# A decoder kernel on one core: half of the attention probabilities turned by plain products with the identity instead of transposes

## The chip, the cores and the metric

The kernel runs on one core of a Trainium2 chip. The number that counts is the device time of one execution in microseconds (us); lower is better. Three runs of the kernel before gave 627.24, 627.5 and 630.34 us, so its median is 627.5. The trace shown here comes from one more execution, taken by the profiler, which took 626.73 us.

## What is computed

Two decoder layers in float32 over 16 sequences of 64 tokens with 128 features:

```
x = LN(x + L0_attn(x))               # causal attention, 16 heads of 8, rotary positions
x = LN(x + L0_xattn(x, ctx))         # keys: 64 of the context, then 64 of x itself; 16 heads of 8
x = LN(x + L0_ffn(x))                # mixture of 8 experts, best 2 of each token, silu
x = LN(x + L1_attn(x))               # a state-space layer: convolution, gates, a scan over time
x = LN(x + L1_xattn(ctx, x, mask))   # 8 heads of 16, keys and values straight from the context
x = LN(x + L1_ffn(x))                # attention with 16 heads of 8, then best 1 of 8 experts, gelu
```

Each attention is `softmax(Q K^T * scale) V`, in four of the six steps. Softmax subtracts the row's maximum, takes the exponential, and the division by the row's sum is done at the end (the sum is an extra column of V that holds ones).

## The kernel before, in words

The 16 sequences are cut into two streams of 8 sequences (512 tokens), stream 0 and stream 1. Both run the same program of small steps, and each engine interleaves the steps of the two streams by a written string of turns (`PE_TURNS`, `ACT_TURNS`, `DVE_TURNS`, `POOL_TURNS`, `SP_TURNS`): the order of all instructions of an engine is fixed, and semaphores make an engine wait. Each stream has four of the eight PSUM banks, `W[s]` (`banks` in the trace).

Attention goes by super-tiles. One super-tile fills the stream's four banks with scores and is then handled as two tiles of 128 x 1024 numbers, c = 0 (banks 0 and 1) and c = 1 (banks 2 and 3). A tile passes these steps:

1. TensorE makes the scores of the whole super-tile (`banks<-KM,QT` in the trace; after a causal or a padding mask where there is one).
2. VectorE takes the maxima (L689), then subtracts them and writes the tile to SBUF (L692, `BIG`).
3. ScalarE takes the exponential in place (L488).
4. TensorE turns the tile in eight blocks of 128 x 128 into the two banks that the tile's scores had (L1042, `banks<-second,BIG`; `second` holds the identity). This is `transpose_probs`.
5. ScalarE copies the turned tile to SBUF (L492).
6. TensorE multiplies it with the values (`attend`, `banks<-V,BIG`), and VectorE divides (L703, L708). The next super-tile's scores of that stream wait for this (`heads_ready`).

There are 36 tiles and so 36 turns of eight blocks: 8 in the first attention, 16 in the cross attention (4 super-tiles a stream), 4 in the attention of the second layer over the context, 8 in the last one. In the cross attention the two streams alternate, and TensorE's order repeats: scores of stream X, `attend` c = 0 of Y, turn c = 1 of Y, `attend` c = 1 of Y, turn c = 0 of X, scores of Y. This piece, from one set of scores to the next, is called a loop below.

Products on TensorE are issued by the helper `mm` (L1027), so nearly all of them carry that one line, and they are told apart by their tiles. A float32 product stands in the trace as two records, a transpose as one: the 8 blocks of a turn are 8 records.

Of the kernel before, what the change touches and what calls it, by code (L numbers as in the profile page):

```python
# [12 lines left out]
P = 128  # L13
# [86 lines left out]
def post_norm_decoder(nc, a, out):  # L100

    with ExitStack() as ctx:
# [67 lines left out]
        def part(blob, table, name, parts=P):  # L170
            return blob[0:parts, table[name][0]:table[name][1]]

        ident = part(second, SECOND, "ident")
# [12 lines left out]
        def weight(name):  # L186
            return part(mid, MID, name)
# [11 lines left out]
        def xt(s):  # L199
            return XT[s][:, :]  # L200

        def xt_tile(s, i):
            return XT[s][:, i * P:i * P + P]

        def padded(s):
            return PADX[s][:, :, :]
# [4 lines left out]
        def probs(s, c):  # L211
            return BIG[s][:, c, :]
# [19 lines left out]
        def gain0(s, e):  # L232
            return (QT, KT)[e % 2][s][:, :]
# [4 lines left out]
        def sorted_x(s):  # L238
            return flat_keys(s)[:, 0:LATE * P].rearrange("p (j d) -> p j d", d=P)
# [10 lines left out]
        def late_hidden(s, t):  # L250
            return flat_big(s)[:, LATE * P + (t % 2) * 512:LATE * P + (t % 2) * 512 + 512]

        def late_hidden_t(s, t):
            return flat_big(s)[:, LATE * P + 1024 + (t % 2) * 512:LATE * P + 1024 + (t % 2) * 512 + 512]
# [18 lines left out]
        def states(s, n):  # L273
            return KMF[s][:, 4 + 2 * (n % 2):6 + 2 * (n % 2), :]
# [750 lines left out]
        def _(pe):  # L1025
            def mm(out_, lhsT, rhs, start=True, stop=True):
                return nc.tensor.matmul(out_, lhsT, rhs, start=start, stop=stop, skip_group_check=True)  # L1027

            def steps(s):
# [7 lines left out]
                def transpose_probs(k):  # L1037
                    c = k % 2
                    pe.wait_ge(sem["probs_ready"][s], k + 1)
                    flat = W[s][:, 2 * c:2 * c + 2, :].rearrange("p a b -> p (a b)")  # L1040
                    for j in range(8):
                        i = nc.tensor.transpose(flat[:, j * P:j * P + P], probs(s, c)[:, j * P:j * P + P], ident)  # L1042
                    i.then_inc(sem["probsT_psum"][s], 1)
                    yield True

# [12 lines left out]
                def attention(k0, supers, tiles, scored, n, values):  # L1058
                    for u in range(supers):
                        if u:  # L1060
                            pe.wait_ge(sem["heads_ready"][s], k0 + 2 * u)
                        yield from scored(u)
                        for c in range(2):
                            yield from transpose_probs(k0 + 2 * u + c)
                            yield from attend(k0 + 2 * u + c, tiles * u, n, values)
# [72 lines left out]
                for b in range(BATCHES):  # L1138
                    i = mm(W[s][64:P, 1 + b // 4, (b % 4) * P:(b % 4) * P + P], XT[s][:, b * 64:b * 64 + 64], weight("wxv"))
# [27 lines left out]
                for i in range(TILES):  # L1167
                    j = mm(W[s][:, 3, i * E:i * E + E], xt_tile(s, i), weight("router"))
# [10 lines left out]
                def spread_gate(k, bank, e, width):  # L1179
                    pe.wait_ge(sem["gT_ready"][s], k + 1)  # L1180
                    return mm(W[s][:, bank, :], select8_b[0:width, e:e + 1].broadcast_to([width, P]),
                              GT[s][0:width, :])
# [19 lines left out]
                for k, what in enumerate(MOE0):  # L1202
                    kind, e, c = what
# [6 lines left out]
                    if kind == "gate":  # L1210
                        i = mm(W[s][:, bank, :], w13[:, e, c * P:c * P + P], xt(s))
                    elif kind == "up":
                        pe.wait_ge(sem["gain_ready"][s], e + 1)
                        i = mm(W[s][:, bank, :], w13[:, e, 256 + c * P:256 + c * P + P], gain0(s, e))
                    else:
                        i = spread_gate(0, bank, e, 24)
# [9 lines left out]
                for c in range(2):  # L1226
                    for j in range(4):
                        i = mm(W[s][:, 1 + c, :], winj[:, j, c * P:c * P + P], padded(s)[:, :, j + 1:j + 65],
                               start=(j == 0), stop=(j == 3))
# [7 lines left out]
                for c in range(2):  # L1237
                    i = mm(W[s][0:96, 1, :], wxp[:, c, :], XS[s][:, c, :], start=(c == 0), stop=(c == 1))
# [4 lines left out]
                for c in range(2):  # L1243
                    i = mm(W[s][:, 2 + c, :], wdt[:, c, :], KT[s][0:DTR, :])
# [13 lines left out]
                for n in range(DSTATE):  # L1258
# [15 lines left out]
                    if n >= 1:  # L1274
                        for c in range(2):
                            i = mm(W[s][:, 2 + c, :], ident, states(s, n - 1)[:, c, :], start=(n == 1), stop=False)
# [3 lines left out]
                for c in range(2):  # L1280
                    i = mm(W[s][:, 2 + c, :], ident, states(s, DSTATE - 1)[:, c, :], start=False)
# [3 lines left out]
                for i in range(TILES):  # L1285
                    for c in range(2):
                        j = mm(W[s][:, 0, i * P:i * P + P], Y[s][:, c, i * P:i * P + P], wout[:, c, :], start=(c == 0),
                               stop=(c == 1))
# [52 lines left out]
                for i in range(TILES):  # L1341
                    j = mm(W[s][:, 3, i * E:i * E + E], xt_tile(s, i), weight("gate_w"))
# [9 lines left out]
                for i in range(TILES):  # L1352
                    j = mm(W[s][:, 3, 96:96 + E], ones_b[:, :], hot[:, i, :], start=False, stop=(i == TILES - 1))
# [4 lines left out]
                for k, g in enumerate(groups):  # L1358
                    for t in range(g.start, g.stop):
                        j = nc.tensor.transpose(W[s][:, k, (t - g.start) * P:(t - g.start) * P + P],  # L1360
                                                sorted_x(s)[:, t, :], ident)
# [5 lines left out]
                for t in range(LATE + 2):  # L1367
# [14 lines left out]
                    if 1 <= t <= LATE:  # L1382
                        pe.wait_ge(sem["act_ready"][s], 16 + t)
                        for c in range(4):
                            j = nc.tensor.transpose(W[s][:, late_bank(t - 1), c * P:c * P + P],  # L1385
                                                    late_hidden(s, t - 1)[:, c * P:c * P + P], ident)
                        j.then_inc(sem["probsT_psum"][s], 1)
                        yield True
                    if t >= 2:
                        pe.wait_ge(sem["hidden_ready"][s], 16 + t - 1)  # L1390
                        for c in range(4):
                            j = mm(W[s][:, late_bank(t - 2), 0:P], late_hidden_t(s, t - 2)[:, c * P:c * P + P],
                                   moe_flat[:, bass.ds(owner[t - 2] + (4096 + c * P), P)], start=(c == 0),
                                   stop=(c == 3))
# [130 lines left out]
```

## Time and profile before

| what | value |
|---|---|
| profiled execution, whole | 626.73 us |
| its span, first to last instruction | 624.9 us |
| TensorE busy | 487.7 us, 78% of the span |
| VectorE busy | 403.1 us, 64% |
| ScalarE busy | 228.8 us, 37% |
| GpSimd busy | 154.5 us, 25% |
| mean granted clock of TensorE | 0.835 of 2.4 GHz |
| the 36 turns of probabilities (L1042) | 288 records, 56.2 us busy |

So 1.8 us of the execution lie outside the span. TensorE's clock has two levels here, 2.4 GHz (shown as 1.00) and 1.2 GHz (0.50); a stretch with a number between has parts at both. The stages in order: first attention up to 65 us, cross attention from 73.6 to about 148, router and the start of the experts to 187, experts to 255, the state-space layer to about 458, the second layer's attentions to 546 (stream 0 ahead of stream 1), then the last experts, whose rows travel through DRAM and back.

In the timeline rows the columns are: start in us, how long the group lasted, engine, line, operation, what is written and read, shapes, number of records, and in brackets idle time before the group and what ended it. A group's length includes the latency of its last record, so that the next group can start some tenths before it ends.

### The profile page before, as it was taken

How to read it: one execution, taken by the hardware profiler on the slowest of the kernel's cores; microseconds unless marked ns; L12 is line 12 of the kernel's file. 1: busy time of each engine (PE TensorE's matmuls, PEld its weight loads, DVE VectorE, ACT ScalarE, POOL GpSimd, SP SyncE). 2: the span in 40 equal slices, each digit the busy share in tenths (PEclk: the TensorE clock that was granted, in tenths of full speed). 3: DMA queues.
4: the chain of work that ended last, by engine and by line, in shares of the span. 5: the costliest groups of instructions: out<-in, count | busy, mean ns of one | idle time of the engine just before them, and what ended most of it. 6: DMA issues, size and time to landing. Idle time of an engine off the chain costs nothing. (4 is left out here: it accounts for less than half of the span.)

```text
span 624.9 us, 8683 instructions
## 1 busy us (share of the span) xinstructions
PE 487.7 (78%) x3526; PEld 302.3 (48%) x3526; DVE 403.1 (64%) x650; ACT 228.8 (37%) x330; POOL 154.5 (25%) x122
## 2 busy tenths in 40 slices
PE   6687689898899999699998466657748676697880
PEld 3457367677555654344432122213425565575670
DVE  3963575644454343999979999997967845362331
ACT  3443363433431224334335432331513543454330
POOL 1020300000100003254546663362440022012203
PEclk9986785655689999799989688887869966599986
DMA  8940000000000000000160001000010000103111
GB/s 296 423 181 2 2 1 2 1 2 1 1 1 0 1 0 1 1 0 2 25 243 1 0 1 36 0 1 0 1 36 1 3 1 18 47 5 93 47 35 46
DMA packets 12630, 24.33 MB, mean 39 GB/s; under 512 B 1168, under 2 KB 8464, under 8 KB 12048
## 3 DMA queue, kind: packets, MB, share of 16 engines
q1 hardware_dynamic: 12080, 22.74, 10.1%
q0 software_dynamic: 512, 1.05, 0.6%
q8 instruction: 28, 0.46, 0.3%
q14 instruction: 10, 0.08, 0.0%
HBM read 21.30 MB, written 3.93 MB: 40 GB/s over the span
## 5 line engine op out<-in xcount | busy, mean ns | idle before, releaser
L447 POOL TENSOR_TENSOR KM<-V,BIG 128x1024 f32<-128x1024 f32 x32 | 87.8, 2745 | 102.6 <-ACT V L598 102.4
L1027 PE MATMUL banks<-SPLITS,select_b 96*128 96x512 bf16 (+1 forms) x112 | 45.2, 419 | 46.5 <-DVE KM L918 22.8
L398 POOL TENSOR_TENSOR RS<-VE,minus_half 128x4 f32<-128x4 f32 x16 | 18.3, 1145 | 250.3 <-DVE VE L673 250.3
L1027 PE MATMUL banks<-moe,BIG 128*128 128x128 f32 (+1 forms) x476 | 76.6, 311 | 3.6 <-DVE BIG L1013 3.3
L1027 PE MATMUL banks<-KM,second 128*128 128x512 f32 x128 | 71.7, 689 | 6.9 <-DVE KM L918 6.9
L913 DVE TENSOR_TENSOR_SCAN KM<-KM 128x1024 f32<-128x1024 f32 x32 | 75.6, 2367 | 1.8 <-POOL KM L447 1.7
L1027 PE MATMUL banks<-V,BIG 128*64 128x18 f32 (+2 forms) x1152 | 52.2, 234 | 21.7 <-ACT BIG L492 21.6
L492 ACT COPY BIG<-banks 128x1024 f32<-128x1024 f32 x36 | 36.3, 1011 | 80.1 <-PE banks L1042 80.1
L1027 PEld LDWEIGHTS banks<-V,BIG 128*64 128x64 f32 x1152 | 48.7, 176 | 35.0 <-ACT BIG L492 32.7
L1027 PEld LDWEIGHTS banks<-moe,BIG 128*128 128x128 f32 x476 | 58.9, 195 | 12.9 <-issue 11.4
L689 DVE TENSOR_REDUCE MX<-banks 128x16 f32<-128x1024 f32 (+1 forms) x36 | 43.9, 1218 | 33.0 <-PE banks L1027 32.9
L1042 PE MATMUL banks<-second,BIG 128*128 128x128 f32 x288 | 56.2, 360 | 9.7 <-ACT BIG L488 9.7
L1027 PEld LDWEIGHTS banks<-SPLITS,select_b 96*128 96x128 bf16 (+1 forms) x112 | 10.9, 100 | 98.4 <-DVE KM L918 33.8
L598 ACT COPY V<-banks 128x512 f32<-128x512 f32 x32 | 18.7, 585 | 105.0 <-PE banks L1027 105.0
L1042 PEld LDWEIGHTS banks<-second,BIG 128*128 128x128 f32 x288 | 45.2, 186 | 13.6 <-ACT BIG L488 11.6
L488 ACT ACTIVATE BIG<-BIG 128x1024 f32<-128x1024 f32 x36 | 38.0, 1059 | 18.4 <-DVE BIG L692 18.4
L692 DVE TENSOR_TENSOR BIG<-banks,MX 128x1024 f32<-128x1024 f32 x36 | 43.9, 1218 | 0.8
L899 DVE TENSOR_TENSOR KM<-banks,BIG 128x1008 f32<-128x1008 f32 x32 | 38.4, 1201 | 7.5 <-PE banks L1027 7.5
L1027 PEld LDWEIGHTS banks<-KM,second 128*128 128x128 f32 x128 | 28.0, 221 | 30.2 <-issue 19.9
L918 DVE TENSOR_TENSOR KM<-KM,banks 128x1024 f32<-128x1024 f32 x32 | 39.0, 1218 | 1.6 <-PE banks L1027 0.8
L590 ACT ACTIVATE KM<-KM,second 128x1008 f32<-128x1008 f32 x32 | 36.4, 1138 | 0.0
L1027 PE MATMUL banks<-XT,moe 128*128 128x512 f32 x64 | 36.2, 674 | 0.0
(177 smaller groups left out, 641.9 us busy)
## 6 DMA issues: line engine op xcount, KB each, us to landing
moe<-in_w_dram SPq DMA_DIRECT2D x8, 512.0 KB, 11.4
KM<-in_ctx_keys_dram SPq DMA_DIRECT2D x2, 1024.0 KB, 16.3
moe<-in_w2b_dram SPq DMA_DIRECT2D x4, 512.0 KB, 7.8
late_x_rows<-in_zeros_dram SPq DMA_DIRECT2D x2, 704.0 KB, 18.7
V<-in_ones_at_dram SPq DMA_DIRECT2D x2, 576.0 KB, 7.2
V<-in_ctx_values_dram SPq DMA_DIRECT2D x2, 576.0 KB, 16.3
mid<-in_mid_dram SPq DMA_DIRECT2D x1, 1128.0 KB, 9.3
V<-in_wide_values_dram SPq DMA_DIRECT2D x2, 544.0 KB, 3.5
```

What stands on the lines that cost most here:

```text
L447: nc.gpsimd.tensor_tensor(states(s, n), key_copies(s, n).unsqueeze(1).broadcast_to([P, 2, TOK]), XU[s], ALU.mult).then_inc(sem["drive_read ...
L488: nc.scalar.activation(probs(s, c), probs(s, c), ACT.Exp, scale=scale).then_inc(sem["probs_ready"][s], 1)
L492: nc.scalar.copy(probs_t(s, c), W[s][:, 2 * c:2 * c + 2, :].rearrange("p a b -> p (a b)")).then_inc(sem["probsT_ready"][s], 1)
L590: nc.scalar.activation(t, t, ACT.Identity, bias=one_col, scale=-1.0).then_inc(sem["decay_ready"][s], 1)
L598: nc.scalar.copy(key_copies(s, n), W[s][:, 1, :]).then_inc(sem["kb_ready"][s], 1)
L689: step(nc.vector.tensor_reduce(mx, sc, AX.X, ALU.max))
L692: nc.vector.tensor_tensor(probs(s, c).rearrange("p (a h k) -> p a h k", a=2, k=keys), sc, mx.unsqueeze(3).broadcast_to([P, 2, heads, keys] ...
L899: nc.vector.tensor_tensor(decays(s, n).rearrange("p c (b t) -> p c b t", t=64)[:, :, :, 1:64], W[s][:, 1:2, :].rearrange("p c (b t) -> p c ...
L913: step(nc.vector.tensor_tensor_scan(state, decays(s, n).rearrange("p c t -> p (c t)"), state, 0.0, ALU.mult, ALU.add))
L918: nc.vector.tensor_tensor(states(s, n), states(s, n), W[s][:, 0:1, :].broadcast_to([P, 2, TOK]), ALU.mult).then_inc(sem["state_used"][s], 1)
L1027: return nc.tensor.matmul(out_, lhsT, rhs, start=start, stop=stop, skip_group_check=True)
L1042: i = nc.tensor.transpose(flat[:, j * P:j * P + P], probs(s, c)[:, j * P:j * P + P], ident)
```

## The change

`turn` is the helper `mm` for tiles with c = 0 and the transpose for tiles with c = 1. Both take the block of probabilities as the stationary operand and the identity as the moving one, and write the same numbers to the same place. What waits for what, the copies and all other engines' work stay as they were, and so do the strings of turns.

```diff
                     flat = W[s][:, 2 * c:2 * c + 2, :].rearrange("p a b -> p (a b)")
                     for j in range(8):
-                        i = nc.tensor.transpose(flat[:, j * P:j * P + P], probs(s, c)[:, j * P:j * P + P], ident)
+                        turn = mm if c == 0 else nc.tensor.transpose
+                        i = turn(flat[:, j * P:j * P + P], probs(s, c)[:, j * P:j * P + P], ident)
                     i.then_inc(sem["probsT_psum"][s], 1)
```

On TensorE in the cross attention, a loop before, from a c = 0 turn to the next (x8 counts products or transposes here, not the trace's records):

```order
L1042 MATMUL banks<-second,BIG 128x128 x8
L1027 MATMUL banks<-KM,QT 64x4x64 x16
L1027 MATMUL banks<-V,BIG 64x9 x16
L1042 MATMUL banks<-second,BIG 128x128 x8
L1027 MATMUL banks<-V,BIG 64x9 x16
L1042 MATMUL banks<-second,BIG 128x128 x8
```

The same place in the changed kernel:

```order
L1027 MATMUL banks<-second,BIG 128x128 x8
L1027 MATMUL banks<-KM,QT 64x4x64 x16
L1027 MATMUL banks<-V,BIG 64x9 x16
L1043 MATMUL banks<-second,BIG 128x128 x8
L1027 MATMUL banks<-V,BIG 64x9 x16
L1027 MATMUL banks<-second,BIG 128x128 x8
```

Nothing moves. The turn that stands right ahead of a set of scores is the c = 0 turn, and it is now a product (L1027); the turn between the two `attend` steps is c = 1 and stays a transpose (now line 1043).

On TensorE near the end of stream 0's last attention, before (`64x18` is the last attention's `attend`, `64x34` that of the attention over the context, stream 1):

```order
L1042 MATMUL banks<-second,BIG 128x128 x8
L1027 MATMUL banks<-V,BIG 64x18 x16
L1042 MATMUL banks<-second,BIG 128x128 x16
L1027 MATMUL banks<-V,BIG 64x18 x16
L1027 MATMUL banks<-V,BIG 64x34 x16
L1027 MATMUL banks<-KM,QT 64x256 x16
```

And in the changed kernel:

```order
L1027 MATMUL banks<-second,BIG 128x128 x8
L1027 MATMUL banks<-V,BIG 64x18 x16
L1043 MATMUL banks<-second,BIG 128x128 x8
L1027 MATMUL banks<-second,BIG 128x128 x8
L1027 MATMUL banks<-V,BIG 64x18 x16
L1027 MATMUL banks<-V,BIG 64x34 x16
L1027 MATMUL banks<-KM,QT 64x256 x16
```

Of the two turns that stood together, the first stays a transpose and the second, stream 1's c = 0 turn, becomes a product.

## Rows read from the trace of the kernel before

**Rows 1.** The page: busy time of each engine, share of the span, instructions.
```profile
PE 487.7 (78%) x3526; PEld 302.3 (48%) x3526; DVE 403.1 (64%) x650; ACT 228.8 (37%) x330; POOL 154.5 (25%) x122
```

**Rows 2.** Busy time by stretch (stretch, length, engines' busy us, clock, DMA): stages.
```profile
21.84:64.78 42.94, 31.91 (x452) 24.84 (x453) 27.19 (x56) 17.87 (x20) 5.58 (x9) 0.82 0.40 161
73.56:148.33 74.77, 65.56 (x848) 51.92 (x849) 45.36 (x65) 31.50 (x34) 1.27 (x1) 0.64 0.01 2
...
187.17:255.00 67.83, 67.24 (x266) 35.72 (x265) 29.31 (x46) 20.50 (x32) 8.25 (x12) 1.00 0.00 0
255.00:458.00 203.00, 149.06 (x540) 65.67 (x540) 189.08 (x166) 70.47 (x93) 101.82 (x47) 0.87 0.07 24
```

**Rows 3.** Timeline of TensorE, a loop of the cross attention nearly all at 2.4 GHz.
```profile
81.64 1.12 PE L1027 MATMUL banks<-KM,QT 32*64 32x256 f32 x32 [0.74 <-DVE V L770]
82.69 1.11 PE L1027 MATMUL banks<-V,BIG 128*64 128x9 f32 x32
83.73 1.09 PE L1042 MATMUL banks<-second,BIG 128*128 128x128 f32 x8
85.92 1.11 PE L1027 MATMUL banks<-V,BIG 128*64 128x9 f32 x32 [1.10 <-ACT BIG L492]
86.96 1.94 PE L1042 MATMUL banks<-second,BIG 128*128 128x128 f32 x8
```

**Rows 4.** Timeline of TensorE, loops at 1.2 GHz, and the stage's end.
```profile
97.58 2.01 PE L1027 MATMUL banks<-KM,QT 32*64 32x256 f32 x32
...
106.22 1.97 PE L1042 MATMUL banks<-second,BIG 128*128 128x128 f32 x8
...
148.33 1.06 PE L1080 MATMUL banks<-second,OH 128*128 128x128 f32 x4
```

**Rows 5.** Busy time by stretch: two single loops of the cross attention.
```profile
97.58:108.12 10.54, 9.44 (x114) 7.59 (x113) 5.44 (x8) 3.94 (x4) 0.00 (x0) 0.50 0.01 2
...
118.66:127.39 8.73, 7.63 (x114) 5.95 (x113) 5.34 (x8) 3.94 (x4) 0.00 (x0) 0.70 0.00 0
```

**Rows 6.** Timeline of TensorE at 2.4 GHz: transposes, and products of the same shape.
```profile
482.72 1.09 PE L1042 MATMUL banks<-second,BIG 128*128 128x128 f32 x8
...
485.96 1.97 PE L1042 MATMUL banks<-second,BIG 128*128 128x128 f32 x16
...
197.81 1.95 PE L1027 MATMUL banks<-moe,BIG 128*128 128x128 f32 x16
```

**Rows 7.** Busy time by stretch: the clock around 87 to 94 us.
```profile
87.10:90.30 3.20, 3.20 (x40) 2.27 (x40) 1.23 (x3) 1.36 (x2) 0.00 (x0) 0.50 0.00 0
90.50:93.70 3.20, 2.26 (x48) 1.87 (x40) 2.87 (x4) 1.31 (x2) 0.00 (x0) 1.00 0.00 0
93.90:97.10 3.20, 3.20 (x39) 3.18 (x40) 2.24 (x5) 0.87 (x1) 0.00 (x0) 0.50 0.02 5
```

**Rows 8.** Timeline of TensorE, the transposes at 541 to 545 us.
```profile
541.23 1.97 PE L1042 MATMUL banks<-second,BIG 128*128 128x128 f32 x8
542.99 2.06 PE L1360 MATMUL banks<-second,KM 128*128 128x128 f32 x11
```

**Rows 9.** Busy time by stretch: the clock in and behind those transposes.
```profile
541.10:544.40 3.30, 3.30 (x19) 3.26 (x18) 0.55 (x2) 1.17 (x2) 0.00 (x0) 0.50 0.02 5
544.40:547.80 3.40, 3.17 (x45) 2.38 (x44) 0.55 (x2) 3.36 (x5) 0.00 (x0) 1.00 0.00 0
```

**Rows 10.** Timeline, first attention: a turn with its wait, and groups at 1.2 GHz.
```profile
30.13 1.09 PE L1042 MATMUL banks<-second,BIG 128*128 128x128 f32 x8 [0.45 <-ACT BIG L488]
...
39.19 1.96 PE L1042 MATMUL banks<-second,BIG 128*128 128x128 f32 x8 [0.50 <-ACT BIG L488]
...
50.93 1.90 PE L1027 MATMUL banks<-V,BIG 128*64 128x18 f32 x32
52.76 1.97 PE L1042 MATMUL banks<-second,BIG 128*128 128x128 f32 x8
```

**Rows 11.** Busy time by stretch: stream 1's last attention.
```profile
520.60:530.80 10.20, 7.51 (x95) 6.81 (x101) 4.79 (x19) 2.98 (x3) 4.11 (x4) 0.50 0.08 27
```

## The prediction

> **What bounds the kernel now.** I read the page's busy shares first, then busy time by stretch with the granted clock, then TensorE's timeline in the attention stages. The shares show TensorE as the busiest engine, 78% of the span [rows 1]. The stretches say where that matters. In the cross attention TensorE is busy 65.56 of 74.77 us at a mean clock of 0.64, and VectorE only 45.36; the experts behind it are TensorE's alone (67.24 of 67.83 us, clock 1.00), so what the cross attention gives back reaches the end; the state-space stage is VectorE's (189.08 of 203 us) and takes no part [rows 2]. What the reader is to see: the cross attention is bound by TensorE's queue, and most of it by TensorE at its lower level, 1.2 GHz.
>
> The timeline gives a loop of it step by step. At 2.4 GHz, start to start [rows 3]: scores 1.05 us, attend 1.04, the c = 1 turn with the wait for ScalarE's copy behind it 2.19, attend 1.04. The c = 0 turn at the end of that loop ran low (1.94); at 2.4 GHz eight transposes behind others take 1.97 - 1.09 = 0.88 [rows 6]. So a loop all at 2.4 GHz is 6.20 us; a loop all at 1.2 GHz is 10.54 and a mixed one 8.73 [rows 5]. The seven loops from 81.64 to 148.33 took 66.69 us, 9.53 each [rows 3, 4]: of the 4.34 between the two levels they paid 3.33, 77%.
>
> **The change, part by part.** It removes 18 x 8 transposes and adds as many float32 products; nothing is moved, no wait added, no DMA touched.
>
> *Price of a c = 0 turn.* A product of this shape is two records, and 16 records of products took 1.95 us, 16 of transposes 1.97 [rows 6]. So a turn goes from 8 to 16 records: 0.88 us more at 2.4 GHz. At 1.2 GHz eight transposes take 1.97 where they take 1.09 at 2.4 [rows 4, 6], 0.88 more, so eight more records there cost 0.88 + 0.88 = 1.76.
>
> *What the clock does.* The level follows what TensorE did before. Behind a stretch in which it ran without a gap (3.20 of 3.20 us, a c = 0 turn and the scores behind it) it went from 0.50 to 1.00; behind one in which it was busy 2.26 of 3.20 (attend, turn, wait) it went back to 0.50 [rows 7]. In a loop at 1.2 GHz the c = 0 turn and the scores stand together, 1.90 from the turn at 106.22 to the scores at 108.12 and 2.01 of scores, 3.9 us without a gap [rows 4, 5], and only some of the loops rise: 97.58 to 108.12 stays at 0.50, the one from 118.66 reaches 0.70 [rows 5]. With the product that stretch is 3.9 + 1.76 = 5.7 us at 1.2 GHz, long enough, I argue, to bring the clock up in nearly each loop; and at 2.4 GHz it holds twice the turn's work. But the gap behind the c = 1 turn, 1.10 us [rows 3], stays, and the clock will still fall there at times. That is the whole question of this change.
>
> Of this the Trainium skill says, in TensorE: Matmul & The Clock Gate (Part 4: PE-mode transpose), that the fast level does not engage for transposes because they don't count as a busy TensorE. The trace disagrees: 19 records, nothing but transposes, filled 541.10 to 544.40 at 0.50, and the clock stood at 1.00 right behind them [rows 8, 9]. By the page the products would be the only activity seen in the turns, and the clock would stay up; by the rows they add to what was already counted. I go by the rows.
>
> *Cross attention.* With the product a loop is 6.20 + 0.88 = 7.08 us at 2.4 GHz and 10.54 + 1.76 = 12.30 at 1.2. VectorE's 5.44 and ScalarE's 3.94 a loop [rows 5] fit under both. If a share f of the 5.22 between them is paid, seven loops take 7 x (7.08 + 5.22 f). The two ends are f = 0, 49.6 us (17.1 less than 66.69), and f = 0.77 as now, 77.7 (11.0 more); they break even at f = (9.53 - 7.08) / 5.22 = 0.47. I take f = 0.2, some 1.0 us lost in each loop to a short fall of the clock, nearer to the upper level than to the lower because the product lengthens just the stretch behind which the clock rose: 7 x 8.12 = 56.9 us, -9.8. The first c = 0 turn stands ahead of scores that wait 0.74 for VectorE's copy of V [rows 3], which hides that much of its 0.88: +0.1.
>
> *First attention*, four c = 0 turns. The first costs 0.9; the second waited 0.45 for its exponentials and hides a part, +0.4 to +0.9; the third ran at 1.2 GHz (1.96), +1.8, or +0.9 if the added work ahead of it keeps the clock up; the fourth +0.9 [rows 10]. Against it, the groups at 50 to 56 us are at 1.2 GHz (an attend 1.90 where 1.11 is possible, a turn 1.97 for 1.09 [rows 3, 6, 10]); if the longer fourth turn keeps the clock up, 0.8 and 0.9 of it come back. The costs are 3.1 to 4.5 without the gift, 1.4 with it, and 0 if the groups beside these two rise as well; I take +1.5, the value with the gift.
>
> *Second layer*, six c = 0 turns. Stream 0's one over the context lies in VectorE's stage: +0.2. The turn at 482.72 is followed by a wait for its copy: +0.9. The second of the two turns at 485.96 holds back an attend: +0.6. The next c = 0 turn lies beside VectorE's norm. Stream 1's two run at 1.2 GHz (0.50 from 520.60 to 530.80 [rows 11]): +1.8 each, against 0.8 for the attend and 0.9 for the c = 1 turn behind each, if the clock has risen by then. So +1.5 to +5.2; I take +2.4.
>
> Sum: 626.7 - 9.8 + 0.1 + 1.5 + 0.2 + 2.4 = 621.1 on the scale of the profiled execution (span 624.9 and 1.8 around it). The median of the runs lies 0.8 above that, so I predict 621.9.
>
> **The rivals.**
>
> *A, the clock stays up.* f = 0 in the cross attention, and the gifts elsewhere arrive: -17.1 + 0.1 + 0 + 0.2 + 1.5, which is 612.2 with the 0.8. For it: each loop carries eight records more, 0.88 us more work in the 7.08 of a loop at 2.4 GHz, with the gaps as they were. The Trainium skill's rule on transposes, weighed above, would end here too. Against it: the fall at 94 us came behind attend, turn c = 1 and the wait, which the change doesn't touch [rows 7].
>
> *B, slower: the lift doesn't last.* The place is the stretch between the scores and the next c = 0 turn, 4.27 us of each 7.08 at 2.4 GHz, in which nothing changes. If the clock falls in it each time and needs the whole long turn at 1.2 GHz to come back, the products are paid at 1.76 and the scores run low too. It decides at f = 0.47; at f = 0.6 the loops cost 71.5, +4.8, with first attention +3 and the second layer +4.5: 640.1 at the full price of everything, 632 near the deciding point.
>
> By the Trainium skill, Perfetto Trace Analysis (Transposes), a logical transpose should be a transpose, since a plain product spends arithmetic on it. That rule, which knows no gain in the clock, is the far end of B, and I give it 0.02 of B's chance: 18 turns at 0.88 to 1.76 would give 16 to 32 us, 643 to 659. The rows agree on the price [rows 6] and leave the clock open.
>
> *C, no change.* f = 0.35 to 0.45: the loops give 4.4 to 0.7, and the other stages take about 4.2: 627 to 631. The same comes out if a loop at 2.4 GHz is held by the chain of one stream (scores, VectorE 2 x 2.4, exponential, turn, copy, attend), which the mixed loops can't rule out.
>
> **How the numbers follow.** Forecast (617 to 625.5): 0.40. A (608 to 617): 0.22. C: 0.21. B: 0.17. What a measurement of this kernel can tell from no change is about 0.5%, 3.1 us: faster is below 624.4, slower above 630.6. Faster: A, and all of the forecast but its upper edge, 0.59. Within: that edge and most of C, 0.22. Slower: B and the end of C, 0.19. The range, 610 to 634, leaves out the best of A and the far half of B, 2 in 10.
>
> **What would show it.** The c = 0 turns as 16 records at line 1027, about 1.97 us at 2.4 GHz, 3.7 at 1.2; 144 records left for the transposes. In the cross attention a mean clock above 0.8 where it was 0.64, and 58 to 62 us in place of 66.69 from the second scores to the first transposes of the heads. The wait for ScalarE's copy behind the c = 1 turn still 1.10. The last attention of stream 1 with the clock up for half of it. The state-space stage and the last experts as long as before. If the cross attention's clock stays below 0.75, the forecast is wrong and B or C holds; if loops at 1.00 take over 7.5 us, the price or the bound is.

## The result, and the profile after

The changed kernel took 624.2 us (median of 21 runs, 620.77 to 632.17) beside 629.22 us for the kernel before: ratio 0.9935, 95% interval 0.991 to 0.9961. Timed once more (e9 below) the ratio was 0.9825, 0.9749 to 0.9902. The ratios here and below leave out executions in a slower state of the chip, so they are not quite the quotients of the medians. The first profiled execution took 624.22 us with a span of 622.4; before it was 626.73 and 624.9. The forecast was 621.9 us and "faster"; the change is under 1% in the first timing, and its interval lies clear of 1.

The page's busy row of the changed kernel answers to [rows 1]: 144 instructions more on TensorE (18 turns of 8 records more), and yet 1.8 us less busy time, because more of it ran at 2.4 GHz.

```profile
PE 485.9 (78%) x3670; PEld 305.1 (49%) x3670; DVE 402.3 (65%) x650; ACT 229.0 (37%) x330; POOL 152.4 (24%) x122
```

Busy time by stretch of the changed kernel, the four stretches of [rows 2] (stretch in us, length, busy us of each engine with its instructions, granted clock, DMA share, GB/s):

```profile
21.84:62.60 40.76, 29.92 (x484) 24.41 (x484) 27.54 (x57) 17.88 (x20) 5.58 (x9) 1.00 0.42 168
71.07:141.11 70.04, 61.36 (x913) 51.38 (x914) 44.76 (x65) 31.50 (x34) 1.27 (x1) 0.84 0.01 2
178.14:246.00 67.86, 67.24 (x266) 35.73 (x265) 29.32 (x46) 20.49 (x32) 8.25 (x12) 1.00 0.00 1
246.00:449.00 203.00, 150.16 (x548) 66.19 (x548) 188.18 (x166) 70.70 (x93) 98.00 (x47) 0.87 0.07 24
```

The clock of the cross attention went from 0.64 to 0.84, that of the first attention from 0.82 to 1.00. The experts' stretch stands as it did (67.86 us at 1.00, 67.83 before). For the state-space layer the row only shows 203 us from the same instruction on; what changed in and behind it stands in the table below. The same view, loop by loop, for the seven loops of the cross attention:

```profile
79.30:88.30 9.00, 7.85 (x122) 6.92 (x121) 5.39 (x8) 3.94 (x4) 0.00 (x0) 0.81 0.01 2
...
96.53:107.10 10.57, 9.47 (x121) 8.02 (x120) 5.35 (x8) 3.94 (x4) 0.00 (x0) 0.66 0.01 2
107.10:115.01 7.91, 6.81 (x121) 5.62 (x121) 5.39 (x8) 3.94 (x4) 0.00 (x0) 0.92 0.01 2
115.01:122.43 7.42, 6.27 (x122) 5.34 (x121) 5.31 (x8) 3.94 (x4) 0.00 (x0) 1.00 0.01 2
...
79.30:141.11 61.81, 53.90 (x842) 46.10 (x842) 37.48 (x56) 27.55 (x28) 0.00 (x0) 0.82 0.01 2
```

Seven loops took 61.81 us in place of 66.69. The clock still falls in most of them, and the timeline of TensorE shows where; this is the loop from 96.53, and the attend and the turn ahead of it (start, length, operation, idle time before it and what ended it):

```profile
92.70 1.10 PE L1027 MATMUL banks<-V,BIG 128*64 128x9 f32 x32 [1.10 <-ACT BIG L492]
93.73 2.87 PE L1027 MATMUL banks<-second,BIG 128*128 128x128 f32 x16
96.53 1.89 PE L1027 MATMUL banks<-KM,QT 32*64 32x256 f32 x32
98.35 1.10 PE L1027 MATMUL banks<-V,BIG 128*64 128x9 f32 x32
99.39 1.09 PE L1043 MATMUL banks<-second,BIG 128*128 128x128 f32 x8
101.58 1.88 PE L1027 MATMUL banks<-V,BIG 128*64 128x9 f32 x32 [1.10 <-ACT BIG L492]
103.39 3.78 PE L1027 MATMUL banks<-second,BIG 128*128 128x128 f32 x16
```

In this loop the attend at 101.58 is the first slow group, right behind the 1.10 us in which TensorE waits for ScalarE's copy of the c = 1 turn; the c = 0 turn (16 records) then costs 3.78 instead of 2.05, and the clock comes back behind it. In the loop before, the attend at 92.70 was still fast and the clock fell a little later, inside the turn (2.87 at 93.73). Every fall in these seven loops starts in the attend or the turn behind that wait. The prediction named that wait as "the whole question of this change".

### The profile page after: what moved, and what is told of

It reads as the page before. It is cut to its first block and busy times, and to the rows that moved or that the text cites. A ratio compares the mean times of both kernels' runs of the same rounds, so it can differ in the third digit from the quotient of the medians.

```text
span 622.4 us, 8971 instructions
## 1 busy us (share of the span) xinstructions
PE 485.9 (78%) x3670; PEld 305.1 (49%) x3670; DVE 402.3 (65%) x650; ACT 229.0 (37%) x330; POOL 152.4 (24%) x122
## 3 DMA queue, kind: packets, MB, share of 16 engines
q0 software_dynamic: 512, 1.05, 0.6%
## 5 line engine op out<-in xcount | busy, mean ns | idle before, releaser
L447 POOL TENSOR_TENSOR KM<-V,BIG 128x1024 f32<-128x1024 f32 x32 | 85.8, 2682 | 104.4 <-ACT V L598 104.4
L1027 PE MATMUL banks<-SPLITS,select_b 96*128 96x512 bf16 (+1 forms) x112 | 45.8, 421 | 46.4 <-DVE KM L918 21.9
L1027 PE MATMUL banks<-moe,BIG 128*128 128x128 f32 (+1 forms) x476 | 76.5, 310 | 3.6 <-DVE BIG L1013 3.2
L1027 PE MATMUL banks<-KM,second 128*128 128x512 f32 x128 | 70.8, 681 | 8.2 <-DVE KM L918 8.2
L1027 PEld LDWEIGHTS banks<-moe,BIG 128*128 128x128 f32 x476 | 58.8, 194 | 12.8 <-issue 11.3
L1027 PE MATMUL banks<-V,BIG 128*64 128x18 f32 (+2 forms) x1152 | 44.9, 220 | 22.0 <-ACT BIG L492 21.6
L1027 PEld LDWEIGHTS banks<-SPLITS,select_b 96*128 96x128 bf16 (+1 forms) x112 | 11.0, 100 | 98.0 <-DVE KM L918 33.9
L1027 PEld LDWEIGHTS banks<-V,BIG 128*64 128x64 f32 x1152 | 41.3, 152 | 33.0 <-ACT BIG L492 32.3
L1027 PE MATMUL banks<-second,BIG 128*128 128x128 f32 x288 | 47.0, 331 | 7.4 <-ACT BIG L488 7.4
L1027 PEld LDWEIGHTS banks<-second,BIG 128*128 128x128 f32 x288 | 43.2, 237 | 9.5 <-ACT BIG L488 8.9
L1027 PEld LDWEIGHTS banks<-KM,second 128*128 128x128 f32 x128 | 27.8, 220 | 31.1 <-issue 19.8
L863 DVE TENSOR_TENSOR BIG<-banks,BIG 128x512 f32<-128x512 f32 x32 | 22.0, 689 | 22.0 <-PE banks L1027 20.6
```

The costliest lines, as they stand in the source:

```text
L447: nc.gpsimd.tensor_tensor(states(s, n), key_copies(s, n).unsqueeze(1).broadcast_to([P, 2, TOK]), XU[s], ALU.mult).then_inc(sem["drive_read ...
L863: nc.vector.tensor_tensor(moe_hidden(s, e, c), W[s][:, AT0[what] % 3, :], moe_act(s, e, c), ALU.mult).then_inc(sem["hidden_ready"][s], 1)
```

## The experiments

All were timed beside the kernel before, in three series: e1 to e4, e5 to e8, e9 to e12; ratios of one series are compared with less doubt than those of different ones. The stages of each profile stand in one table, one profiled execution a kernel. Its first column is the seven loops, from the second scores to the first transposes of the heads; the others are differences from before in us, each worked out from the start times of the same VectorE instructions in both traces: first attention, the state-space layer (SSM), its end (stream 0's next attention begins there), second layer. The columns are not the whole span: the stretch between the loops and the experts and the last experts are left out. In the last experts the spans moved by another -0.3 us (changed kernel), +1.6 (e9), +3.0 (e8) and +1.2 (e4), with the same instructions in all of them.

| kernel | ratio (95%) | loops | first att. | SSM | SSM end | 2nd layer | span |
|---|---|---|---|---|---|---|---|
| before | 1 | 66.69 | 0 | 0 | 0 | 0 | 624.9 |
| changed | 0.9935 (0.991-0.9961) | 61.81 | -2.6 | -1.8 | +4.3 | +4.5 | 622.4 |
| e9 changed again | 0.9825 (0.9749-0.9902) | 54.77 | -2.6 | 0.0 | +1.1 | +2.1 | 615.0 |
| e1 cross only | 0.9918 (0.9867-0.997) | 61.68 | +3.9 | -0.1 | 0.0 | 0.0 | 623.6 |
| e8 first, cross | 0.9914 (0.9857-0.9971) | 55.55 | -0.9 | -0.1 | 0.0 | 0.0 | 616.4 |
| e2 all but cross | 0.9992 (0.9903-1.008) | 68.22 | -0.9 | -1.7 | +4.3 | +4.5 | 634.8 |
| e3 turned twice | 0.9925 (0.9874-0.9977) | 59.62 | -1.2 | -0.1 | +1.1 | +3.4 | 620.2 |
| e10 both turns, cross | 0.986 (0.9783-0.9937) | 62.94 | 0.0 | -1.2 | +0.3 | +0.1 | 619.8 |
| e11 c = 1, cross | 0.9889 (0.9834-0.9944) | 62.80 | -0.3 | +0.4 | 0.0 | 0.0 | 623.8 |
| e4 gap filled | 0.968 (0.963-0.9729) | 47.03 | -0.2 | 0.0 | 0.0 | 0.0 | 603.3 |
| e7 half filled | 0.9745 (0.9684-0.9807) | 47.03 | 0.0 | -1.8 | +4.3 | +0.4 | 605.6 |
| e5 filled, products | 0.9798 (0.9736-0.9861) | 51.86 | 0.0 | -1.9 | +4.3 | +0.4 | 612.3 |
| e12 four in two | 0.9592 (0.9531-0.9653) | 47.02 | +1.6 | -1.9 | +4.3 | +0.4 | 608.0 |
| e6 filled everywhere | 0.9635 (0.9584-0.9686) | 47.03 | -3.5 | -1.8 | +2.8 | -0.8 | 598.7 |

e2's profiled execution was its longest (636.65 us; its others took 624.91 to 636.3). In its loops the instructions are those of before, and they took 68.22 us at a clock of 0.57; its later stages read as the changed kernel's.

**e1 and e2: the change in the cross attention alone, and everywhere else.** Of the edit, the one line that differs:

```diff
+                        turn = mm if c == 0 and 4 <= k < 12 else nc.tensor.transpose        # e1
+                        turn = mm if c == 0 and not 4 <= k < 12 else nc.tensor.transpose    # e2
```

> Products for the c = 0 turns of the cross attention alone (8 of the 18). Theory M (each c = 0 turn costs 0.88 us at 2.4 GHz and 1.76 at 1.2, and the work it adds keeps the clock up where two streams alternate): the cross attention's seven loops again near 62 us and the stage behind it 2 us shorter as in the changed kernel, first attention and second layer as before; 0.988 to 0.994 of the kernel before. Rival L (the gain is only where the clock's steps happen to fall): 0.998 to 1.004, the loops anywhere between 60 and 70 us.

> Products for the other ten c = 0 turns alone (four of the first attention, six of the second layer). Theory M: first attention 2 to 3 us shorter at a clock near 1.00, second layer 4 us longer, sum 0.999 to 1.006; the cross attention's loops as before, 66 us or more. Rival L: no stage differs by more than 1.5 us from before.

e1 has the ratio of the whole change (0.9918), e2 has 0.9992. The interval of e2 is wide enough to hold 0.9935 too, so the stages have to decide. In the cross attention the same instructions as the changed kernel's took 61.81, 54.77, 61.68 and 55.55 us (changed, e9, e1, e8), those of before 66.69 and 68.22 (before, e2): the gain is made there. What e2's products change elsewhere, -0.9 us in the first attention and +4.5 in the second layer, adds up to a loss in that execution.

One thing in e1 was not expected: its first attention, which has the instructions of before, took 3.9 us more at a clock of 0.76. So much can one execution differ in one stage.

**e3: the blocks of c = 0 transposed twice, no products** (the lines in place of the plain transpose of before).

```diff
+                        for again in range(2 if c == 0 else 1):
+                            i = nc.tensor.transpose(flat[:, j * P:j * P + P], probs(s, c)[:, j * P:j * P + P], ident)
```

> No products: each block of a c = 0 turn is turned by a transpose, twice, into the same place, so a turn has 16 records as in the changed kernel. Theory M (only the amount of work counts): as the changed kernel, 0.990 to 0.998, clock of the cross attention near 0.8. Rival P (the Trainium skill, TensorE: Matmul & The Clock Gate, Part 4: transposes don't count as a busy TensorE): the clock stays near 0.64 or below in the cross attention, the added records are paid at 1.76 us a turn, and it takes 1.02 to 1.045.

The ratio is that of the products, 0.9925, and the loops took 59.62 us, between the two executions of the changed kernel. The clock over these loops was 0.84. This is nearly the same amount of TensorE time in another kind of instruction, so nothing here hangs on products being products, and rival P is refuted.

**e4: all transposes, and the gap behind the c = 1 turn filled** (lines added to the kernel before).

```diff
+                    if c == 1 and 4 <= k < 12:
+                        for j in range(8):
+                            nc.tensor.transpose(W[s][:, 1, 0:P], ident, ident)
```

The eight transposes of the identity go to a bank that nobody reads before it is written again; they stand behind the semaphore of the c = 1 turn, where TensorE waits for ScalarE's copy.

> All turns are transposes as before, and in the cross attention eight more transposes of the identity follow each c = 1 turn, behind its semaphore, into a bank that nothing reads: they lie in the 1.10 us in which TensorE waits for ScalarE's copy. Theory M: the gap that lets the clock fall is filled, loops at 2.4 GHz take 6.2 to 6.5 us, and the seven of them 45 to 52: 0.970 to 0.982. If only the longer stretch of turn and scores matters and not the gap, the clock stays near 0.65, the filler costs some 0.6 us a loop: 1.00 to 1.01. Rival P: the same 1.00 to 1.01.

The ratio is 0.968, a little better than the 0.970 to 0.982 expected: 3.2% where the change gave 0.7% in one timing and 1.8% in the other. The stretch of the seven loops, and one loop in the timeline:

```profile
82.31:129.34 47.03, 43.30 (x841) 36.51 (x841) 37.44 (x56) 27.32 (x29) 0.00 (x0) 1.00 0.01 2
```

```profile
95.62 1.12 PE L1027 MATMUL banks<-KM,QT 32*64 32x256 f32 x32
96.67 1.11 PE L1027 MATMUL banks<-V,BIG 128*64 128x9 f32 x32
97.71 1.09 PE L1042 MATMUL banks<-second,BIG 128*128 128x128 f32 x8
98.64 1.04 PE L1046 MATMUL banks<-second 128*128 128x128 f32 x8
99.90 1.10 PE L1027 MATMUL banks<-V,BIG 128*64 128x9 f32 x32 [0.23 <-ACT BIG L492]
100.94 1.09 PE L1042 MATMUL banks<-second,BIG 128*128 128x128 f32 x8
102.28 1.09 PE L1027 MATMUL banks<-KM,QT 32*64 32x256 f32 x28 [0.24 <-DVE OH L708]
```

The filler (98.64) adds nothing to the loop: attend still starts 2.19 us behind the c = 1 turn, as in [rows 3]. The clock never falls. What is late next is VectorE's write of the heads (line 708), 0.24 to 0.49 us in six of the seven loops. The loops give 19.7 us; the stretch from them to the experts, which holds one more filled turn, gives 3.8 more.

**e5: the filler and the products together.** The diff is e4's, with `mm if c == 0 and 4 <= k < 12`.

> The filler of eight transposes behind each turn of c=1 in the cross attention, and the products with the identity for the turns of c=0 there. If all that the products bring is more work for TensorE, and the filler has already raised the clock of the seven loops to 2.4 GHz, the products now cost only their own time on the path: 7.08 - 6.20 = 0.88 us a loop by the rows at 2.4 GHz, so loops of 7.5 to 7.6 us instead of 6.7 (e4: 47.0 us in seven), 53 us in seven, and a ratio some 0.010 above e4's 0.968, at 0.975 to 0.982. If the product brings something of its own (a block of it is quicker turned, or the copy or the attention behind it starts earlier), the loops stay at 6.7 us and the ratio at 0.968.

```profile
82.00:133.86 51.86, 49.88 (x898) 43.47 (x897) 37.44 (x56) 27.57 (x28) 0.00 (x0) 1.00 0.01 2
```

With the clock at 1.00 anyway the products only cost: 51.86 - 47.03 = 4.8 us in seven loops, 0.69 each (expected 0.88), and the ratio goes from 0.968 to 0.9798. The two ratios are of different series, but their intervals stand apart and the loops say the same. The same eight turns made products are a gain at a low clock and a loss at a high one. 0.69 is less than the price of a loop, since e4's wait for VectorE is gone: no scores wait for line 708 in e5's loops.

**e7: four transposes in the gap instead of eight.**

> As e4, with four transposes instead of eight behind each turn of c=1 of the cross attention, transposes everywhere. They are half of e4's added work, 0.5 us a loop; the products of the change add 0.88 us a loop at 2.4 GHz. If the amount of work alone moves the clock, four give a clock between none (f = 0.77 of the loop time at 1.2 GHz, 66.7 us) and eight (none at 1.2 GHz, 47.0 us): 50 to 60 us in seven loops, ratio 0.97 to 0.985. If the place of the work counts (a gap that is filled, rather than work that is longer), four in the gap already do as much as eight: 45 to 49 us in seven, ratio 0.965 to 0.972. If there is a step that four don't reach, 62 to 67 us and 0.99 to 1.0.

```profile
97.19 1.09 PE L1042 MATMUL banks<-second,BIG 128*128 128x128 f32 x8
98.12 0.60 PE L1046 MATMUL banks<-second 128*128 128x128 f32 x4
99.39 1.11 PE L1027 MATMUL banks<-V,BIG 128*64 128x9 f32 x32 [0.67 <-ACT BIG L492]
```

The remaining wait is 0.67 us, and the loops take 47.03 us at 1.00, as with eight. The place of the work counts, by the second theory. The ratio, 0.9745, is 0.007 above e4's and outside the 0.965 to 0.972 that this theory expected, though the loops are what it said; the profile has the difference of the spans, 2.3 us, nearly all at the end of the SSM stage (+4.3, less 1.8 ahead of it), of which below.

**e10 and e11: products for both turns, and for the c = 1 turns alone**, in the cross attention (`turn = mm if 4 <= k < 12`; `mm if c == 1 and 4 <= k < 12`).

> Products for both turns in the cross attention alone (c=0 and c=1), transposes elsewhere: double the added work of e1. If the amount of work sets the clock, the loops are at 2.4 GHz nearly all the time and 6.70 + 2 x 0.63 = 8.0 us each (by e4's loops and e5's price of a product), 56 us in seven against 61.7 us in e1: ratio 0.98 to 0.99. If one product a loop had given what there was to gain and the rest of the low clock has another cause, the second product only costs, and the loops are 64 to 68 us, ratio 0.995 to 1.01.

> Products for the turns of c=1 in the cross attention alone, transposes elsewhere: the same amount as e1 in the other half. By the amount of work the loops are those of e1 and e8 (57 to 62 us in seven), ratio 0.988 to 0.996. If the half matters (the turn of c=1 is the last before the wait in which TensorE idles, and its copy and attention end the loop), they are more than 2 us off that.

e10's loops took 62.94 us: neither the 56 of "the amount alone" nor quite the 64 to 68 of the other side. Its ratio, 0.986, is the one expected by the amount. A loop of it at 1.00 is 8.38 us, not the 8.0 expected, so seven such loops would be 58.7, and 4.3 us went to the low clock. Two of its loops, and a piece of the timeline of the second:

```profile
82.46:90.84 8.38, 7.22 (x130) 6.34 (x129) 5.48 (x8) 3.94 (x4) 0.00 (x0) 1.00 0.01 2
90.84:100.31 9.47, 8.31 (x129) 7.33 (x128) 5.31 (x8) 3.94 (x4) 0.00 (x0) 0.88 0.01 2
```

```profile
93.04 2.05 PE L1027 MATMUL banks<-second,BIG 128*128 128x128 f32 x16
96.20 1.11 PE L1027 MATMUL banks<-V,BIG 128*64 128x9 f32 x32 [1.10 <-ACT BIG L492]
97.23 3.15 PE L1027 MATMUL banks<-second,BIG 128*128 128x128 f32 x16
```

Each loop carries 16 records more than before, and behind the 1.10 us gap the clock falls all the same in three of the seven loops (3.15 at 97.23 where 2.05 is the fast turn). e7 has four records more, in the gap, and never falls. So my first reading of e3, that the amount of work sets the clock, was only half of it. The clock over the seven loops was 0.57 and 0.59 with plain turns (e2, before), 0.79 to 0.94 in the six profiles with one turn of 16 records a loop, and 0.92 with two, so added work does raise it. But what lets the clock fall in these loops is the gap: it fell in all nine profiles that have the gap of 1.10 us, and in none of the five in which it is filled. The gap does not bring a fall each time, and which loop it strikes was not found. e11 agrees on the amount (62.80 and 0.9889, e1's within their spread): its first four loops are at 1.00 and 7.30 to 7.42 us, the next at 0.67 and 0.66, the last at 0.50.

```profile
104.87:112.29 7.42, 6.27 (x122) 5.34 (x121) 5.48 (x8) 3.94 (x4) 0.00 (x0) 1.00 0.01 2
112.29:122.78 10.49, 9.39 (x121) 7.96 (x120) 5.44 (x8) 3.94 (x4) 0.00 (x0) 0.67 0.01 2
...
133.32:145.53 12.21, 11.11 (x121) 9.70 (x121) 5.57 (x8) 3.94 (x4) 0.00 (x0) 0.50 0.01 1
```

A product loop all at 1.2 GHz is thus 12.21 us, where the prediction had 12.30.

**e8 and e9: the change without the second layer, and the whole change once more.** e8 is `mm if c == 0 and k < 12`; e9 is the changed kernel.

> Products for the turns of c=0 in the first attention and the cross attention, transposes in the second layer (of the change, the part up to turn 11 of each stream). Up to the second layer it is the changed kernel: loops 61.8 us in seven. If the second layer's +3.6, -0.0 and +1.0 us come from its own products, they go, and the span is about 4.5 us below the changed kernel's, 618 us, ratio about 0.986. If they come from a clock that arrives there at another moment, they stay, and the ratio is that of the changed kernel, 0.9935. The +4.3 us at the end of the SSM stage, ahead of those products, should stay by both.

> The changed kernel once more, for how far one profiled execution of it stands from another. If the length of the seven loops and the 4.3 us at the end of the SSM stage are fixed by the instructions, its stages against before repeat within 0.5 us each: loops 61.8 us in seven, +4.3 us at the end of the SSM stage, +3.6 and +1.0 us in the second layer. If the clock meets the stages at another moment in each execution, the loops lie between 57 us (as e8, the same code up to there) and 62, the +4.3 us comes or goes, and only the second layer's +3.6 and +1.0 us, where the products are, stay. Ratio 0.990 to 0.997 by both.

Both missed in the loops: 55.55 us (e8) and 54.77 (e9), the same instructions as the 61.81. e9's ratio, 0.9825, and its second layer, +2.1, lie outside what was expected as well, so the lengths are not fixed by the instructions. e8's ratio came out at 0.9914 where 0.986 was expected, with an interval that holds both that and the changed kernel's: the whole times do not show what leaving out the second layer gives.

Two answers come from the stages. First, the second layer's products are a cost of the change: without them (e8) the stages there are 0.0, with them +4.5, +2.1 and, in e2, +4.5. Secondly, my expectation that the +4.3 us at the end of the SSM stage would stay was wrong. It is not in e9, the same kernel, nor in e8, which has the changed kernel's instructions up to there, and it is in e7 and e12, which have no products at all. Three timelines of TensorE at that place, the changed kernel, then e8, then e7:

```profile
413.25 0.61 PE L1027 MATMUL banks<-SPLITS,select_b 96*128 96x512 bf16 x1 [3.54 <-DVE KM L918]
...
420.61 6.28 PE L1027 MATMUL banks<-PAD,second 128*128 128x512 f32 x8 [0.77 <-ACT QT L607]
```

```profile
412.58 0.61 PE L1027 MATMUL banks<-SPLITS,select_b 96*128 96x512 bf16 x1 [4.57 <-DVE KM L918]
...
419.28 3.67 PE L1027 MATMUL banks<-PAD,second 128*128 128x512 f32 x8 [0.77 <-ACT QT L607]
```

```profile
398.88 0.61 PE L1027 MATMUL banks<-SPLITS,select_b 96*128 96x512 bf16 x1 [3.54 <-DVE KM L918]
...
406.23 6.26 PE L1027 MATMUL banks<-PAD,second 128*128 128x512 f32 x8 [0.77 <-ACT QT L607]
```

The eight products of the padding mask take 3.67 us when the clock is back before them and 6.3 when it is not; both come behind a long idle time of TensorE in VectorE's stage. In eight of the fourteen profiles of the table the products took 3.67 us behind an idle time of 4.6 us, in the other six 6.3 behind one of 3.5. Which earlier moment decides between the two was not found. It is worth about 2.5 us of span in either direction, and no edit here controls it. One profile of the changed kernel shows -2.5 us and the next -9.9; this place has some 1.4 us of the difference between them (+2.5 against +1.1, each with the stretch ahead), and the larger part is the loops (61.81 and 54.77).

**e6 and e12: more filler.** e6 is e4's edit with `if c == 1`; e12 has four transposes `if c == 1 and k < 12`.

> The same filler behind the turn of c=1 of every attention (18 turns instead of 8), transposes everywhere. If more work in gaps raises the clock wherever it was low, the first attention (clock 0.82 before) loses about 3 us and the second layer's stretch from 468 to 544 us some 3 to 6 us more: span 593 to 600, ratio 0.95 to 0.965. If the filler in those stages stands in front of work of the other stream that was ready, or the clock falls elsewhere in exchange, the span is that of e4 (603) or up to 3 us longer, ratio 0.966 to 0.975.

> Transposes everywhere, and four more behind each turn of c=1 in the first attention and the cross attention (e6 had eight in all the attentions, e7 four in the cross attention alone). If four do as much as eight and the filler of the second layer gave nothing (e6's stretches there sum to +2.6 us with the end of the SSM stage), this is the shortest of all: span 598 to 603, ratio 0.955 to 0.967. If e6's -3.5 us in the first attention was the moment of the clock alone, it is that of e7, 0.97 to 0.975.

Medians 602.33 us (e6) and 605.62 (e12), beside about 629.2 for before. Their intervals overlap each other's and e4's; in the first attention e6 gained 3.5 us, as expected, and e12 lost 1.6, with all the loops alike. e6's second layer gave 0.8 us where 3 to 6 were expected, and e12's profiled execution (609.84 us; four others took 603.03 to 605.68) has a span of 608.0 where 598 to 603 was expected. Filling the cross attention's gap is what is shown; what filler brings in the other attentions is not separated from the moment of the clock. The medians of e4, e6, e7 and e12 lie below those of both kernels.

## Why the prediction was right, point by point

*Direction and size.* 621.9 forecast, 624.2 measured, 620.58 in the second timing. The sum was -5.6 us against the profile; the medians moved by -5.0 and -8.7. The direction and the place of the gain were right, but that the number came so close is in part luck. In the first profile the terms were, forecast and measured: first attention +1.5 and -2.6, loops -9.8 and -4.9, from the loops to the experts 0 and -1.8, the state-space layer with its end 0 and +2.5, second layer +2.6 and +4.5, last experts 0 and -0.3. The errors have both signs and cancel in good part (-2.5 in that profile), and e9's profile, at -9.9, lies at 616.83 us inside the range that was given to rival A.

*Price of a turn.* Right at 1.2 GHz: 3.78 for 16 records, where 3.7 was forecast. At 2.4 GHz turn to scores was 1.98 instead of 1.76, and scores to attend 1.17 instead of 1.05. So a product loop at the upper level is 7.42 (115.01 above, and every loop of e5), not 7.08. This term was too small by 0.34 a loop, 2.4 us in seven.

*A transposes-only loop at 2.4 GHz* was put at 6.20 us; e4 shows 6.53 to 6.90: what follows the c = 0 turn starts 1.21 to 1.58 us behind it where 0.88 was assumed, in six of seven loops with a wait of 0.24 to 0.49 for VectorE. Rival C named that chain; it exists, but it is too short to matter before the clock is up.

*The share of low clock* (f, the part paid of the way from a loop at 1.00 to one at 0.50). With 7.42 and 12.21 as the two ends, the changed kernel's loops paid 0.29 of the difference, e9's 0.08; f = 0.2 lay between, and nothing in the rows had fixed it. The loops gave 4.9 and 11.9 us where 9.8 was forecast. The argument for it, that a longer turn ends the low stretch, is what the timeline shows: the loop from 107.10, behind the 3.78 us turn, stands at 0.92, and the one after it at 1.00. Of the other signs, the wait of 1.10 stayed and the cross attention's clock passed 0.8. The loops lay in the 58 to 62 us in the first profile, below them in e9. The last attention of stream 1, which was to have the clock up for half of it, did not: 0.59 from 517 to 542 us. Rival B (the lift doesn't last) is refuted at 61.81 and 54.77, rival A (it stays) as well, by the loops at 0.66 and by 54.77 where it had 49.6.

*First attention*: +1.5 was wrong in sign. In the four profiles with products there it was -2.6, -2.6, -0.9 and -0.9, with a clock of 1.00 in the first of them, and -1.2 with the blocks turned twice (e3); with the instructions of before it was -0.3 to +3.9. The step that failed was to grant the risen clock to two groups alone.

*Second layer*: +2.6 were forecast (2.4 and 0.2), +4.5 and +2.1 came. The terms as written add up to 1.7 to 5.1, not quite the +1.5 to +5.2 of the range. The turn ahead of its wait cost 0.95 (479.12 - 475.97 against 2.20 before; 0.9 forecast), and the pair of turns 0.65 up to the attends (0.6). The turn that was priced at nothing, beside VectorE's norm, was not free. First the kernel before, then the changed one:

```profile
495.00 1.09 PE L1042 MATMUL banks<-second,BIG 128*128 128x128 f32 x8 [0.48 <-ACT BIG L488]
497.19 1.11 PE L1027 MATMUL banks<-V,BIG 128*64 128x18 f32 x32 [1.10 <-ACT BIG L492]
500.20 1.97 PE L1042 MATMUL banks<-second,BIG 128*128 128x128 f32 x8 [1.90 <-ACT BIG L488]
503.27 1.90 PE L1027 MATMUL banks<-V,BIG 128*64 128x18 f32 x32 [1.10 <-ACT BIG L492]
```

```profile
490.09 3.25 PE L1027 MATMUL banks<-second,BIG 128*128 128x128 f32 x16 [0.48 <-ACT BIG L488]
494.44 1.90 PE L1027 MATMUL banks<-V,BIG 128*64 128x18 f32 x32 [1.10 <-ACT BIG L492]
...
499.34 1.90 PE L1027 MATMUL banks<-V,BIG 128*64 128x18 f32 x32 [1.10 <-ACT BIG L492]
```

From the turn to its attend it is 4.35 us, 2.19 for the same two before: the clock fell inside the turn. The wait of 1.90 for the exponentials before took up a part of it, so that 1.0 us is left up to the second attend (9.25 against 8.27). In e9 the clock did not fall there, and the same steps took 7.39; this place is the largest part of the 2.4 us between the two executions. Stream 1's two turns cost about what was forecast: the one at 517.02 +1.15 with its attend still at 1.90, the one at 534.25 +1.8, and behind it the clock was up and 2.3 us came back. From the first of them to the last attend it was +0.6 here and +1.4 in e9.

*Other stages as long as before*: wrong in the single profile. From the end of the loops to the experts it was 187.17 - 148.33 = 38.84 us and is 178.14 - 141.11 = 37.03, and the end of the SSM stage took 4.3 us more, less the 1.8 ahead of it, all of it with unchanged instructions and another moment of the clock. The last experts stayed within 0.3.

*The rule on transposes*: e3 has the ratio 0.9925 with transposes alone, and e4's loops stand at 1.00 though every instruction added to them is a transpose. By the Trainium skill, TensorE: Matmul & The Clock Gate (Part 4: PE-mode transpose), the fast level does not engage for transposes. The runs disagree, as [rows 8, 9] did.

*The far end of rival B*: with the clock up, 0.69 us a turn are lost (e5). By the Trainium skill, Perfetto Trace Analysis (Transposes), a logical transpose should be a transpose, since that skips the arithmetic of a plain product; in time the runs agree with it there, and disagree where the clock is low.

## What to carry to other kernels

Where a stage is bound by TensorE and its granted clock is low, look first for the gap behind which the clock falls, and put work that nobody needs into that gap: four dummy transposes, 0.6 us inside a 1.10 us wait, took 19.7 us from the seven loops (e7), where the products took 4.9 and 11.9. Work that lengthens the path instead of filling a gap pays only while the clock is low, and turns into a loss as soon as it is high (e5). A kernel whose clock rises and falls needs more than one profile before a difference of 5 us in a stage that was not touched is explained.

## What was not expected of the hardware

- Behind a gap of 1.10 us in each loop the clock fell again and again, in nine profiles, with 0, 8 and 16 records of work added around it; with the gap cut to 0.67 or 0.23 us it held 1.00 through all seven loops in each of five profiles (e4 to e7, e12).
- A turn of products is slower than twice the transposes only by 0.09 us a loop (7.42 in the changed kernel against 7.33 in e3, both at 1.00), so "products" and "transposes twice" are nearly one edit in time.
- The same instructions took 61.81 and 54.77 us in two executions, and the only difference found between them is when the clock fell.
